# The state's part of w and the decayed query products formed on VectorE from PSUM

## The chip, the cores and the metric

The kernel runs as one program on all 8 cores of one Trainium2 chip. The metric is the device time in microseconds of the slowest core, the median of several executions. The program keeps all five engines busy: TensorE (PE), VectorE (DVE), ScalarE (ACT), GpSimd (POOL) and SyncE (SP), which issues the DMAs.

## The reference

The reference is a sequence layer. Its first half is a gated delta rule with 8 heads, each with 8 modes, and its second half a two-layer local attention network, which the change does not touch. For each token the delta rule does, per mode and head:

```
S = S * exp(g)                       # decay of the 64x64 state
kv = einsum('mbhk,mbhkv->mbhv', k_t, S)
dv = (v_t - kv) * beta
S = S + k_t[..., :, None] * dv[..., None, :]
o_t = einsum('mbhk,mbhkv->mbhv', q_t, S)
```

q and k are projected, normalised and turned by a rotation that differs per mode. The outputs are summed over the modes with softmax weights.

## The kernel before

A core works on one sequence of 1024 tokens and keeps the outputs of its last 640. The function `delta` cuts the sequence into chunks of C = 128 tokens and the 8 heads into G = 2 groups of L = 4 lanes (one head each). That gives 16 rounds (2 groups times 8 chunks, c = 0 to 7). A round `meets` a state when c > 0, and is `full` when c >= 3: only then outputs are wanted, so queries are needed. It `carries` its state on unless c = 7. Of the 16 rounds 14 meet and 10 are full.

The token-by-token rule is done chunk by chunk: per lane and mode, w = v - (decayed keys with state) is solved against a unit lower triangular 128 x 128 matrix. VectorE inverts its four 32 x 32 diagonal blocks (`take_blocks`, `invert_rows`, `finish_inverses`, which ends in the transpose L1211), one round ahead. TensorE then goes through the four block rows (`times_inverse` L827 and `less_earlier` L810), ScalarE copies each result (L994) and VectorE adds (`add_earlier`, L1218). This is the solve.

The order on each engine is written by hand as a loop over `periods`, with m the round that is solved, n the next and n2 the one after. Every engine's queue runs strictly in the order below; semaphores join them.

- TensorE in a period: keys of m with the state (`with_state`, L800, signals `ks_ps`), for a full m queries with the state (L800, `qs_ps`), `log_decays(n)` (L753 to L759), `keys_with_keys(n)` (L770), the solve of m with projections of n2 between (L735, L743), the new state (L882, L887), the outputs of m for lanes 0 and 1 (L902, L905), `keys_with_queries(n)` for those lanes (L770, `kq_ps`), the same two for lanes 2 and 3, and `turn_keys(n)` (L794).
- VectorE: for a full m `less_state(m)`, then am of n (`decayed_products`, L1152), `take_blocks(n)`, the adds of the solve with `invert_rows(n)` between, ue (L1248), the sums of the query part (L1258), `finish_inverses(n)` (products L1189, sums L1196, transpose L1211).
- ScalarE: copies of keys-with-state from PSUM to w (L1002, `ks_copied`), of queries-with-state (L1016), the exponentials of the decays (L961), the copies of the solve (L994), the state (L1040), the copies of keys-with-queries to qm (`copy_kq`, L967, `kq_copied`) and of the turned keys (`copy_kt`, L973).
- GpSimd: for m with c = 1 or 2 `less_state(m)`; decay of the state (L1106) and of the query part (L1111), `rotate_queries(n)` (L1073, L1076), the weighting of u (L1125), for a full n the product qm = qm * decay (L1130), and `rotate_keys(n2)`.

`less_state` itself is two instructions a lane over 128 x 512: w = w * gate (L561) and w = w + v (L563).

PSUM has one bank pair `ps_main` per lane (`pm`) and only two rooms `ps_front` (`pf`): lanes 0 and 2 share the first, 1 and 3 the second. `take_room(b, read, count)` on TensorE waits until the last use of the room was read, and notes what will tell that its own use was read.

Of the kernel before, what the change touches and what calls it, by code (L numbers as in the profile page):

```python
# [29 lines left out]
L = 4  # L30
# [53 lines left out]
def nth(k, b):  # L84

    return k * L + b + 1
# [465 lines left out]

def less_state(nc, eng, q, m, w_, v_, gate):

    ops = nc.vector if m.full else nc.gpsimd
    eng.wait_ge(q["v_copied"], nth(m.r, L - 1))
    for b in range(L):
        eng.wait_ge(q["ks_copied"], nth(m.k, b))  # L560
        ops.tensor_tensor(w_[b][:], w_[b][:], over(gate[:, b, 0:M], DV), ALU.mult).then_inc(q["ks_scaled"], 1)  # L561
        eng.wait_ge(q["ks_scaled"], nth(m.k, b))
        ops.tensor_tensor(w_[b][:], w_[b][:], times(v_[m.r % 2][:, b, :], M), ALU.add).then_inc(q["w_ready"], 1)  # L563


def delta(nc, t, xt, ident, wh, modew, cs, turn):
# [10 lines left out]
    with ExitStack() as ctx:  # L577
# [7 lines left out]
        def projections(n, b):  # L585
# [25 lines left out]
            for a in (blk_room, inv_room)]  # L611
# [12 lines left out]
              for lanes in am]  # L624
# [10 lines left out]

        names = ("const_in const_b w_in table_in turn_in rows_in proj_ps sumsq_q sumsq norms qk_normed "
                 "v_copied qkT_ps x_copied rot_product kr_ready qr_ready decay_ps "
                 "decay_ready kk_ps am_ready kq_ps kq_copied qm_ready kt_ps kt_copied inv_start blk_ready inv_step "
                 "invt_ready ks_ps ks_copied ks_scaled w_ready ue_ready qs_ps qs_copied qs_scaled qs_summed uw_ready "
                 "o_ps o_ready s_zeroed ds_ps s_decayed s_done o_out norm_step").split()  # L640
        q = {n: sem(n) for n in names}
        gates_in = [sem(f"gates_in{k}") for k in range(2)]
# [72 lines left out]
        def _(pe):  # L715
# [64 lines left out]

            def keys_with_queries(n, lanes):
                for b in lanes:
                    take_room(b, q["kq_copied"], nth(n.f, b))
                    pe.wait_ge(q["qr_ready"], nth(n.f, b))
                    keys_with(b, kr[n.r % 2][b], qr[b], q["kq_ps"])

# [54 lines left out]
            for m, n, n2 in periods:  # L841
# [7 lines left out]
                        with_state(b, kr[m.r % 2][b], q["ks_ps"])  # L849
                if m.full:  # L850
                    for b in range(L):
                        pe.wait_ge(q["ks_copied"], nth(m.k, b))
                        with_state(b, qr[b], q["qs_ps"])
                if n:
                    log_decays(n)
# [57 lines left out]
        def _(act):  # L913
# [47 lines left out]
                    nc.scalar.activation(decay[b][:].rearrange("p m c -> p (m c)"), pf[b][:],  # L961
                                         ACT.Exp).then_inc(q["decay_ready"], 1)

            def copy_kq(n, lanes):
                for b in lanes:
                    act.wait_ge(q["kq_ps"], nth(n.f, b))
                    nc.scalar.activation(qm[b][:].rearrange("p m c -> p (m c)"), pf[b][:],  # L967
                                         ACT.Copy).then_inc(q["kq_copied"], 1)

            def copy_kt(n):  # L970
                for b in range(L):
                    act.wait_ge(q["kt_ps"], nth(n.s, b))
# [23 lines left out]
            for m, n, n2 in periods:  # L996
                if n and not m.meets:
                    decays(n)
                for b in range(L):
                    if m.meets:  # L1000
                        act.wait_ge(q["ks_ps"], nth(m.k, b))
                        nc.scalar.activation(w_[b][:].rearrange("p m v -> p (m v)"), pm[b][:], ACT.Copy)\  # L1002
                          .then_inc(q["ks_copied"], 1)
                    else:

                        act.wait_ge(q["v_copied"], nth(m.r, b))
                        if m.r > 0:
                            act.wait_ge(q["o_ps"], nth(ROUNDS[m.r - 1].f, b))
                        nc.scalar.activation(w_[b][:], times(v_[m.r % 2][:, b, :], M), ACT.Copy)\
                          .then_inc(q["w_ready"], 1)  # L1010
                if m.full:

                    act.wait_ge(q["invt_ready"], m.r + 1)
                    for b in range(L):
                        act.wait_ge(q["qs_ps"], nth(m.f, b))
                        nc.scalar.activation(qs[b].rearrange("p m v -> p (m v)"), pm[b][:],  # L1016
                                             ACT.Copy).then_inc(q["qs_copied"], 1)
                if n and m.meets:
                    decays(n)
                copy_u(m, 0)  # L1020
                copy_u(m, 1)
                if n2:
                    squares_and_values(n2, (0, 1))
                copy_u(m, 2)
                if n2:
                    normalise(n2, (0, 1))
                    copy_x(n2, (0, 1))
                copy_u(m, 3)
                if n2:
                    squares_and_values(n2, (2, 3))  # L1030
                    normalise(n2, (2, 3))
                if m.carries:

                    if m.r == 0:
                        act.wait_ge(q["s_zeroed"], L)
                    for b in range(L):
                        act.wait_ge(q["ds_ps"], nth(m.s, b))
                        for e in range(2):
                            own = slice(e * DK, (e + 1) * DK)
                            cp = nc.scalar.activation(  # L1040
                                state[b][own, :, e, :],
                                pm[b][own, :].rearrange("p (g e v) -> p g e v", g=PAIRS, e=2)[:, :, e], ACT.Copy)
                        cp.then_inc(q["s_done"], 1)
                if n2:
                    copy_x(n2, (2, 3))
                for half in ((0, 1), (2, 3)):
                    if m.full:
                        for b in half:
                            act.wait_ge(q["o_ps"], nth(m.f, b))
                            nc.scalar.activation(inter[:, b, :], pm[b][:, 0:DV], ACT.Copy).then_inc(q["o_ready"], 1)  # L1050
                    if n and n.full:
                        copy_kq(n, half)
                if n and n.carries:
                    copy_kt(n)

        @block.gpsimd
        def _(pool):
# [37 lines left out]
            for m, n, n2 in periods:  # L1095
                gate = gates[m.r % 2]
                pool.wait_ge(gates_in[m.r % 2], 16 * (m.r // 2 + 1))
                if m.meets and not m.full:
                    less_state(nc, pool, q, m, w_, v_, gate)
                for b in range(L if m.meets and m.carries else 0):  # L1100

                    pool.wait_ge(q["ks_copied"], nth(m.k, b))
                    if m.full:
                        pool.wait_ge(q["qs_copied"], nth(m.f, b))
                    flat = state[b][:].rearrange("p g e v -> p (g e) v")
# [14 lines left out]
                if m.full:  # L1120

                    for b in range(L):
# [1 line left out]
                        first = (m.g * L + b) * M  # L1124
                        nc.gpsimd.tensor_tensor(w_[b][:], u_[b], over(modew[:, first:first + M], DV),  # L1125
                                                ALU.mult).then_inc(q["uw_ready"], 1)
                if n and n.full:
                    for b in range(L):
                        pool.wait_ge(q["kq_copied"], nth(n.f, b))
                        nc.gpsimd.tensor_tensor(qm[b][:], qm[b][:], decay[b][:], ALU.mult).then_inc(q["qm_ready"], 1)  # L1130
                if n2:
                    if n2.c == 0:
                        pool.wait_ge(q["table_in"], 16 * n2.g)
# [4 lines left out]
        def _(dve):  # L1138
# [39 lines left out]
            def finish_inverses(n):  # L1178
# [29 lines left out]
                if n.r > 0:  # L1208
# [2 lines left out]
                nc.vector.transpose(invt[:].rearrange("p t u -> p (t u)"),  # L1211
                                    inv_room[:, 0:Q * Q]).then_inc(q["invt_ready"], 1)

            def add_earlier(m, k):
                rows_k = slice(k * Q, (k + 1) * Q)
                for b in range(L):
# [9 lines left out]
            for m, n, n2 in periods:  # L1226
                gate = gates[m.r % 2]
                dve.wait_ge(gates_in[m.r % 2], 16 * (m.r // 2 + 1))
                if m.full:
                    less_state(nc, dve, q, m, w_, v_, gate)  # L1230

                if n:
                    for b in range(L):
# [25 lines left out]
                                                ALU.add).then_inc(q["qs_summed"], 1)  # L1259
                if n:  # L1260
                    finish_inverses(n)


def layer_norm(dve, nc, x, stats, mv, stats_ready, mv_ready, n, apart):
# [706 lines left out]
```

## Time and profile before

| | |
|---|---|
| median of 3 runs | 1940.47 us (1936.64 to 1949.56) |
| span of the profiled execution, slowest core (7) | 1935.8 us |
| spans of the eight cores | 1923.3 to 1935.8 us |
| TensorE busy (matmul) | 1580.1 us, 82% |
| VectorE busy | 1389.9 us, 72% |
| ScalarE busy | 693.1 us, 36% |
| GpSimd busy | 994.8 us, 51% |
| mean granted TensorE clock, core 7 | 0.754 |

Busy times are averages over stages with different limits: setup fills about the first 130 us, the 16 rounds of `delta` run to about 1670 us, the rest is the attention network. What sets a round has to be read from the instructions in order of time. The granted clock is a share of 2.4 GHz; 0.50 is 1.2 GHz.

### The profile page before, as it was taken

The numbers are of one execution on the slowest core, as the hardware profiler recorded it, in microseconds if no ns is written. First come the engines' busy times: TensorE is split into PE (matmuls) and PEld (weight loads), VectorE is DVE, ScalarE is ACT, GpSimd is POOL, SyncE is SP. The second block draws the span as 40 slices with busy tenths as digits, with TensorE's granted clock in tenths as the row PEclk, the third lists the DMA queues.
The fourth block names the chain that finished last, engine by engine and source line by source line (L and its number), as shares of the span: only waits on it lengthen the run. The fifth ranks groups of instructions, "written<-read, shape, count | busy, mean of one in ns | idle before, by whom it ended". The sixth has DMA issues, their size and how long they took to land. (4 is left out here: it accounts for less than half of the span.)

```text
span 1935.8 us, 33747 instructions; the slowest of 8 cores (1923.3 to 1935.8 us)
## 1 busy us (share of the span) xinstructions
PE 1580.1 (82%) x13962; PEld 1398.0 (72%) x13962; DVE 1389.9 (72%) x1568; ACT 693.1 (36%) x1429; POOL 994.8 (51%) x677
## 2 busy tenths in 40 slices
PE   0346689898989898989998998989898987687685
PEld 0224679796979797968888796979797976376474
DVE  7747785969597969695875969796969772554553
ACT  1353142433343333332342434333333222454462
POOL 5316062839384938471553748493938342620521
PEclk9766585867697868675785868786869577898797
DMA  1030000000000000100000000000000002300000
GB/s 33 19 104 5 1 4 1 4 3 3 1 7 2 7 15 7 63 10 1 7 4 1 4 3 3 2 7 2 7 2 5 2 4 69 94 1 1 0 1 8
DMA packets 19161, 24.98 MB, mean 13 GB/s; under 512 B 4528, under 2 KB 15322, under 8 KB 18498
## 3 DMA queue, kind: packets, MB, share of 16 engines
q1 hardware_dynamic: 18146, 22.49, 3.7%
q8 instruction: 113, 1.85, 0.4%
q10 hardware_dynamic: 864, 0.33, 0.1%
q14 instruction: 38, 0.31, 0.1%
HBM read 15.67 MB, written 7.14 MB: 12 GB/s over the span
## 5 line engine op out<-in xcount | busy, mean ns | idle before, releaser
L827 PE MATMUL ps_main<-delta_w,delta_invt 32*32 32x64 f32 x4096 | 368.6, 271 | 10.7 <-DVE delta_w L563 9.2
L994 ACT ACTIVATE delta_u<-ps_main 32x512 f32<-32x512 f32 x256 | 150.7, 589 | 627.7 <-PE ps_main L827 627.7
L827 PEld LDWEIGHTS ps_main<-delta_w,delta_invt 32*32 32x32 f32 x4096 | 354.5, 154 | 19.7 <-issue 18.9
L1218 DVE TENSOR_TENSOR delta_w<-delta_w,ps_main 32x512 f32<-32x512 f32 x192 | 129.8, 686 | 277.8 <-PE ps_main L810 277.0
L810 PE MATMUL ps_main<-delta_u,delta_am 32*32 32x64 f32 (+2 forms) x3072 | 316.3, 299 | 0.0
L810 PEld LDWEIGHTS ps_main<-delta_u,delta_am 32*32 32x32 f32 (+2 forms) x3072 | 306.1, 165 | 13.3 <-issue 13.1
L1073 POOL TENSOR_TENSOR delta_rotated<-delta_xqk,cs 128x1024 f32<-128x1024 f32 x104 | 286.4, 2754 | 16.7 <-ACT delta_xqk L950 11.3
L1062 POOL TENSOR_SCALAR delta_rn<-delta_ss 128x2 f32<-128x2 f32 (+1 forms) x64 | 22.1, 345 | 463.7 <-ACT delta_sq L926 460.8
L770 PE MATMUL ps_front<-delta_kr 64*128 64x128 f32 x1024 | 104.4, 372 | 120.8 <-DVE delta_am L1152 115.7
L1130 POOL TENSOR_TENSOR delta_qm<-delta_qm,delta_decay 128x1024 f32<-128x1024 f32 x40 | 147.2, 3709 | 82.9 <-ACT delta_qm L967 82.8
L770 PEld LDWEIGHTS ps_front<-delta_kr 64*128 64x128 f32 x1024 | 94.0, 274 | 126.8 <-DVE delta_am L1152 121.6
L1171 DVE TENSOR_TENSOR delta_terms<-delta_blk,delta_inv 128x2 f32<-128x2 f32 (+14 forms) x240 | 137.5, 573 | 7.7
L1162 DVE STREAM_TRANSPOSE delta_blk<-delta_am 32x1024 f32<-32x1024 f32 x64 | 124.0, 1937 | 2.0
L1076 POOL TENSOR_TENSOR delta_kr<-delta_rotated 128x512 f32<-128x512 f32 x64 | 122.4, 1913 | 5.0
L1152 DVE SCALAR_TENSOR_TENSOR delta_am<-ps_front,delta_decay 128x1024 f32<-128x1024 f32 x64 | 77.0, 1222 | 41.6 <-PE ps_front L770 41.1
L561 DVE TENSOR_TENSOR delta_w<-delta_w,delta_gates 128x512 f32<-128x512 f32 x40 | 98.5, 2462 | 0.0
L1189 DVE TENSOR_TENSOR delta_qs<-delta_inv,delta_blk 128x2048 f32<-128x2048 f32 x16 | 90.1, 5630 | 0.0
L961 ACT ACTIVATE delta_decay<-ps_front 128x1024 f32<-128x1024 f32 x64 | 65.4, 1029 | 53.7 <-PE ps_front L759 53.6
L1175 DVE TENSOR_REDUCE delta_inv<-delta_terms 128x2 f32<-128x2 f32 (+14 forms) x240 | 78.2, 326 | 8.2
L902 PE MATMUL ps_main<-delta_w,delta_qm 128*128 128x128 f32 x640 | 80.1, 279 | 0.0
L1125 POOL TENSOR_TENSOR delta_w<-delta_u,modew 128x512 f32<-128x512 f32 x40 | 47.1, 1206 | 60.4 <-ACT delta_u L994 60.4
L902 PEld LDWEIGHTS ps_main<-delta_w,delta_qm 128*128 128x128 f32 x640 | 75.9, 195 | 1.1
(287 smaller groups left out, 3026.9 us busy)
## 6 DMA issues: line engine op xcount, KB each, us to landing
scratch_cs_s<-setup_turns SPq DMA_DIRECT2D x1, 2048.0 KB, 12.3
cs<-scratch_cs_s SPq DMA_DIRECT2D x1, 2048.0 KB, 7.8
kept_wqkv<-in_wqkv SPq DMA_DIRECT2D x2, 768.0 KB
wh<-in_Wh SPq DMA_DIRECT2D x2, 640.0 KB, 8.3
scratch_rows_s<-setup_rows SPq DMA_DIRECT2D x2, 640.0 KB
delta_rows<-scratch_rows_s SPq DMA_DIRECT2D x16, 80.0 KB
scratch_o_s<-delta_inter SPq DMA_DIRECT2D x10, 128.0 KB, 1.7
scratch_gate_s<-setup_gate SPq DMA_DIRECT2D x2, 512.0 KB, 4.4
```

Source lines behind the costliest of these rows:

```text
L561: ops.tensor_tensor(w_[b][:], w_[b][:], over(gate[:, b, 0:M], DV), ALU.mult).then_inc(q["ks_scaled"], 1)
L770: mm = nc.tensor.matmul(pfm[b][:, place(i), :], keys[own, i // 2, :], right[own, i // 2, :], start=True, stop=True)
L810: mm = nc.tensor.matmul(pmv[b][rows_k, i, :], am[m.r % 2][b][0:k * Q, place(i), rows_k], u_[b][0:k * Q, i, :], start=True, stop=True)
L827: mm = nc.tensor.matmul(pmv[b][rows_k, i, :], invt[rows_k, :, b * M + place(i)], w_[b][rows_k, i, :], start=True, stop=True)
L902: nc.tensor.matmul(pm[b][:, 0:2 * DV], qm[b][:, place(i), :], twice(w_[b][:, i, :]), start=(i == 0), stop=False)
L994: nc.scalar.activation(u_[b][rows_k], pmv[b][rows_k], ACT.Copy).then_inc(u_copied[k], 1)
L1073: nc.gpsimd.tensor_tensor(rotated[:], x, cs[:, :, b], ALU.mult).then_inc(q["rot_product"], 1)
L1076: nc.gpsimd.tensor_tensor(dst, rotated[:, 0], rotated[:, 1], ALU.add).then_inc(done, 1)
L1130: nc.gpsimd.tensor_tensor(qm[b][:], qm[b][:], decay[b][:], ALU.mult).then_inc(q["qm_ready"], 1)
L1162: nc.vector.transpose(blk[rows_k].rearrange("p t s -> p (t s)"), am4[n.r % 2][rows_k, :, :, rows_k].rearrange("p b m t -> p t (b m)"))\
L1171: nc.vector.tensor_tensor(prod, blk_diag[:, :, i, 0:i].unsqueeze(2).broadcast_to([P, 2, i, i]), inv_diag[:, :, 0:i, 0:i].rearrange("p g j ...
L1218: nc.vector.tensor_tensor(w_[b][rows_k], w_[b][rows_k], pmv[b][rows_k], ALU.add).then_inc(r_ready[k - 1], 1)
```

## The change

`less_state` runs on VectorE in all 14 rounds that meet a state, and reads keys-with-state from PSUM: it multiplies by the gate in place in PSUM and adds v into w in SBUF. ScalarE's copies L1002 are gone. Queries-with-state, which go into the same PSUM banks, now wait for `w_ready`, and the decay of the state on GpSimd for `ks_ps`. The decayed queries qm are one product on VectorE, PSUM times decay, in a new function `decayed_queries` that stands behind `finish_inverses(n)`; ScalarE's copies L967 and GpSimd's products L1130 are gone. The room of keys-with-queries is free when qm is ready. The diff, without the lists of semaphore names:

```diff
-def less_state(nc, eng, q, m, w_, v_, gate):
-
-    ops = nc.vector if m.full else nc.gpsimd
-    eng.wait_ge(q["v_copied"], nth(m.r, L - 1))
+def less_state(nc, dve, q, m, w_, pmv, v_, gate):
+
+    dve.wait_ge(q["v_copied"], nth(m.r, L - 1))
     for b in range(L):
-        eng.wait_ge(q["ks_copied"], nth(m.k, b))
-        ops.tensor_tensor(w_[b][:], w_[b][:], over(gate[:, b, 0:M], DV), ALU.mult).then_inc(q["ks_scaled"], 1)
-        eng.wait_ge(q["ks_scaled"], nth(m.k, b))
-        ops.tensor_tensor(w_[b][:], w_[b][:], times(v_[m.r % 2][:, b, :], M), ALU.add).then_inc(q["w_ready"], 1)
+        dve.wait_ge(q["ks_ps"], nth(m.k, b))
+        nc.vector.tensor_tensor(pmv[b], pmv[b], over(gate[:, b, 0:M], DV), ALU.mult).then_inc(q["ks_scaled"], 1)
+        dve.wait_ge(q["ks_scaled"], nth(m.k, b))
+        nc.vector.tensor_tensor(w_[b][:], pmv[b], times(v_[m.r % 2][:, b, :], M), ALU.add).then_inc(q["w_ready"], 1)
@@ tensor: keys_with_queries
-                    take_room(b, q["kq_copied"], nth(n.f, b))
+                    take_room(b, q["qm_ready"], nth(n.f, b))
@@ tensor: queries with the state
-                        pe.wait_ge(q["ks_copied"], nth(m.k, b))
+                        pe.wait_ge(q["w_ready"], nth(m.r, b))
@@ scalar: copy_kq and its call are removed
-            def copy_kq(n, lanes):
-                for b in lanes:
-                    act.wait_ge(q["kq_ps"], nth(n.f, b))
-                    nc.scalar.activation(qm[b][:].rearrange("p m c -> p (m c)"), pf[b][:],
-                                         ACT.Copy).then_inc(q["kq_copied"], 1)
@@ scalar: the copy of keys-with-state
-                    if m.meets:
-                        act.wait_ge(q["ks_ps"], nth(m.k, b))
-                        nc.scalar.activation(w_[b][:].rearrange("p m v -> p (m v)"), pm[b][:], ACT.Copy)\
-                          .then_inc(q["ks_copied"], 1)
-                    else:
+                    if not m.meets:
@@ gpsimd
-                if m.meets and not m.full:
-                    less_state(nc, pool, q, m, w_, v_, gate)
                 for b in range(L if m.meets and m.carries else 0):
 
-                    pool.wait_ge(q["ks_copied"], nth(m.k, b))
+                    pool.wait_ge(q["ks_ps"], nth(m.k, b))
@@ gpsimd
-                if n and n.full:
-                    for b in range(L):
-                        pool.wait_ge(q["kq_copied"], nth(n.f, b))
-                        nc.gpsimd.tensor_tensor(qm[b][:], qm[b][:], decay[b][:], ALU.mult).then_inc(q["qm_ready"], 1)
@@ vector
+            def decayed_queries(n, lanes):
+
+                for b in lanes:
+                    dve.wait_ge(q["kq_ps"], nth(n.f, b))
+                    if n.f > 0:
+                        dve.wait_ge(q["o_ps"], nth(n.f - 1, b))
+                    nc.vector.tensor_tensor(qm[b][:], pfm[b], decay[b][:], ALU.mult).then_inc(q["qm_ready"], 1)
+
@@ vector
-                if m.full:
-                    less_state(nc, dve, q, m, w_, v_, gate)
+                if m.meets:
+                    less_state(nc, dve, q, m, w_, pmv, v_, gate)
@@ vector, end of the period
                 if n:
                     finish_inverses(n)
+                if n and n.full:
+                    decayed_queries(n, range(L))
```

## Rows read from the trace of the kernel before

**Rows 1.** Timeline of all engines, from round 11 to 12: start, length (us), engine, line.
```profile
1257.35 2.06 PE L770 MATMUL ps_front<-delta_qr,delta_kr 64*128 64x128 f32 x32
...
1263.55 2.06 PE L770 MATMUL ps_front<-delta_qr,delta_kr 64*128 64x128 f32 x32
...
1265.84 3.92 PE L794 MATMUL ps_front<-turn,delta_kr 128*128 128x128 f32 x32 [0.23 <-ACT delta_qm L967]
...
1266.18 6.01 DVE L1189 TENSOR_TENSOR delta_qs<-delta_inv,delta_blk 128x2048 f32<-128x2048 f32 x1
...
1273.17 3.74 PE L800 MATMUL ps_main<-delta_state,delta_qr 128*128 128x128 f32 x32
...
1275.67 1.25 DVE L1211 STREAM_TRANSPOSE delta_invt<-delta_inv 128x1024 f32<-128x1024 f32 x1
...
1276.74 0.38 PE L753 MATMUL ps_front<-delta_laterb,delta_identb 128*128 128x512 bf16 x1
...
1283.45 0.37 PE L770 MATMUL ps_front<-delta_kr 64*128 64x128 f32 x1
...
1284.91 1.16 PE L770 MATMUL ps_front<-delta_kr 64*128 64x128 f32 x16 [0.25 <-ACT delta_decay L961]
...
1292.58 2.36 DVE L1152 SCALAR_TENSOR_TENSOR delta_am<-ps_front,delta_decay 128x1024 f32<-128x1024 f32 x2
...
1297.37 4.02 PE L827 MATMUL ps_main<-delta_w,delta_invt 32*32 32x64 f32 x61
```
**Rows 2.** Waits of TensorE, 150 to 1640 us: total us, times, longest.
```profile
PE ps_front L770 <- DVE delta_am L1152: 115.7, 15, 27.0
```
**Rows 3.** Timeline, F and first solve product, first and last of eight rounds.
```profile
453.50 1.25 DVE L1211 STREAM_TRANSPOSE delta_invt<-delta_inv 128x1024 f32<-128x1024 f32 x1
...
475.45 1.81 PE L827 MATMUL ps_main<-delta_w,delta_invt 32*32 32x64 f32 x15
...
1470.84 1.25 DVE L1211 STREAM_TRANSPOSE delta_invt<-delta_inv 128x1024 f32<-128x1024 f32 x1
...
1494.93 2.25 PE L827 MATMUL ps_main<-delta_w,delta_invt 32*32 32x64 f32 x36
```
**Rows 4.** Timeline, F and am at round 1 (c = 1).
```profile
288.67 1.25 DVE L1211 STREAM_TRANSPOSE delta_invt<-delta_inv 128x1024 f32<-128x1024 f32 x1
...
289.94 2.36 DVE L1152 SCALAR_TENSOR_TENSOR delta_am<-ps_front,delta_decay 128x1024 f32<-128x1024 f32 x2
```
**Rows 5.** Lines of the kernel: times executed, ns min/median/max, first and last start.
```profile
L561 DVE TENSOR_TENSOR delta_w<-delta_w,delta_gates x40: 649/2852/2897, 454.7 to 1579.5; 128x512 f32<-128x512 f32 x40
...
L563 DVE TENSOR_TENSOR delta_w<-delta_w,delta_v x40: 692/1636/1649, 455.4 to 1580.2; 128x512 f32<-128x512 f32 x40
...
L1218 DVE TENSOR_TENSOR delta_w<-delta_w,ps_main x192: 672/685/695, 222.8 to 1615.9; 32x512 f32<-32x512 f32 x192
...
L1152 DVE SCALAR_TENSOR_TENSOR delta_am<-ps_front,delta_decay x64: 1185/1225/1226, 150.8 to 1495.0; 128x1024 f32<-128x1024 f32 x64
...
L1130 POOL TENSOR_TENSOR delta_qm<-delta_qm,delta_decay x40: 2352/3238/5987, 437.6 to 1564.1; 128x1024 f32<-128x1024 f32 x40
```
**Rows 6.** Timeline, TensorE after a long wait, and a slow L753.
```profile
210.04 3.78 PE L770 MATMUL ps_front<-delta_kr 64*128 64x128 f32 x32 [26.97 <-DVE delta_am L1152]
...
1188.18 0.61 PE L753 MATMUL ps_front<-delta_laterb,delta_identb 128*128 128x512 bf16 x1
```
**Rows 7.** Busy us of PE, PEld, DVE, ACT, POOL; granted clock; DMA share, GB/s.
```profile
210.00:214.00 4.00, 3.96 (x35) 3.74 (x36) 2.47 (x3) 0.00 (x0) 0.00 (x0) 0.50 0.02 4
```
**Rows 8.** Timeline, last round: F and the last product of the first step.
```profile
1571.24 1.25 DVE L1211 STREAM_TRANSPOSE delta_invt<-delta_inv 128x1024 f32<-128x1024 f32 x1
...
1583.01 0.31 PE L827 MATMUL ps_main<-delta_w,delta_invt 32*32 32x64 f32 x1
```
**Rows 9.** Timeline, L1189: GpSimd idle, then GpSimd rotating keys.
```profile
200.47 3.68 DVE L1189 TENSOR_TENSOR delta_qs<-delta_inv,delta_blk 128x2048 f32<-128x2048 f32 x1
...
269.01 6.02 DVE L1189 TENSOR_TENSOR delta_qs<-delta_blk,delta_inv 128x2048 f32<-128x2048 f32 x1
```

More of the change, by code:

```diff
@@ L637, in delta @@
                  "v_copied qkT_ps x_copied rot_product kr_ready qr_ready decay_ps "
-                 "decay_ready kk_ps am_ready kq_ps kq_copied qm_ready kt_ps kt_copied inv_start blk_ready inv_step "
-                 "invt_ready ks_ps ks_copied ks_scaled w_ready ue_ready qs_ps qs_copied qs_scaled qs_summed uw_ready "
+                 "decay_ready kk_ps am_ready kq_ps qm_ready kt_ps kt_copied inv_start blk_ready inv_step "
+                 "invt_ready ks_ps ks_scaled w_ready ue_ready qs_ps qs_copied qs_scaled qs_summed uw_ready "
                  "o_ps o_ready s_zeroed ds_ps s_decayed s_done o_out norm_step").split()
@@ L1050, in _ @@
                             nc.scalar.activation(inter[:, b, :], pm[b][:, 0:DV], ACT.Copy).then_inc(q["o_ready"], 1)
-                    if n and n.full:
-                        copy_kq(n, half)
                 if n and n.carries:
@@ L1126, in _ @@
                                                 ALU.mult).then_inc(q["uw_ready"], 1)
-                if n and n.full:
-                    for b in range(L):
-                        pool.wait_ge(q["kq_copied"], nth(n.f, b))
-                        nc.gpsimd.tensor_tensor(qm[b][:], qm[b][:], decay[b][:], ALU.mult).then_inc(q["qm_ready"], 1)
                 if n2:
```

## The prediction

> **What bounds the kernel now.** I read the cores first: all eight lie within 0.7% of each other, so one core stands for all. The profiled span is 1935.8 us; the median of the runs is 1940.5, so I add every difference to both. Then the instructions in order of time around one change of round, because shares of busy time (TensorE 82%, VectorE 72%) do not say which engine sets a round. [rows 1] show such a change, from round 11 to 12, both full. Call F the moment at which the transposed inverse is finished (L1211: 1275.67 + 1.25 = 1276.9). VectorE is never idle for long before F: finish_inverses ends there, its last large product (L1189) from 1266.18. TensorE meanwhile does everything else that the next round needs: the key-query products (L770), the turned keys (L794), keys with state (L800), queries with state (L800 again), the decays (L753 to 1283.5) and half of keys-with-keys. Then it stands: am of the next round (L1152) starts only at 1292.58, F + 15.7, and the solve (L827) at 1297.37, F + 20.4. In between VectorE did only less_state. So the path is F, less_state on VectorE, am, two keys-with-keys, solve, next inverse, next F; TensorE's non-solve work is hidden under it. The waits of TensorE say the same in one line: 115.7 us in 15 waits before L770 for am [rows 2].
>
> The eight rounds c = 3 to 6 of both groups all look so: first L827 at F + 20.7 in the first, F + 22.8 in the last [rows 3]; the eight lie at 20.4 to 22.8, mean 21.9. A round c = 1 or 2 is shorter: less_state is on GpSimd and am starts at F at once (289.94 against 288.67 + 1.25 = 289.92) [rows 4].
>
> **Part 1, less_state on VectorE from PSUM.** Today L561 costs 2852 ns and L563 1636 ns in the median, but 649 and 692 at their smallest [rows 5]; the long ones stand while GpSimd rotates keys. Four lanes give the 15.7 to 17.8 us. An operation of the same width with one operand in PSUM (L1218, 512 elements) took 672 to 695 ns in 192 executions, and L1152 (1024 elements, PSUM) 1185 to 1226 in 64, GpSimd busy or not [rows 5]. So I take 0.69 us for each of the eight instructions, with the gap of 0.03 between them: 4 x 1.43 = 5.7 us. No row shows VectorE writing to PSUM; bounds: 0.65 (the smallest L561) and twice L1218, 1.4, for the four multiplications. The nearest row is L1218, which I take. The gain in a full round is 10 to 12 us, if the inputs are there at F.
>
> For stretched instructions the Trainium skill (SBUF — State Buffer, section "Who interferes with whom") says that a VectorE instruction with two SBUF inputs contends with a GpSimd instruction that reads SBUF, for one shared port pair held for the whole instruction, and one with at most one SBUF input does not. The rows agree: 2852 against 649 with two SBUF inputs, no stretch with one in PSUM. By that rule less_state costs the same 5.7 us.
>
> In c = 1 and 2 nothing covers it: GpSimd did it beside am; now it stands ahead of am in VectorE's order, and keys with state are long ready. 4 rounds x 5.7 = **+22.8 us**.
>
> **Part 2, decayed queries on VectorE.** ScalarE's 40 copies and GpSimd's 40 products (median 3238 ns [rows 5]) go. Neither was on the path. VectorE gets 40 products of 1024 elements from PSUM, 1.22 us by L1152, placed behind finish_inverses, so from F to F + 5.0.
>
> The decisive edit is a wait. keys_with_queries takes the room of ps_front for lanes 2 and 3 only when qm of lanes 0 and 1 is made. Before, ScalarE's copies (L967) gave it free at once: even the products behind the second pair of copies, turn_keys, start at 1265.84 [rows 1], 11 us ahead of F; now VectorE gives it at F + 1.2. TensorE's queue is in order, and behind this wait stand, in order: kq of lanes 2 and 3, turn_keys, keys with state, and in the next period queries with state, log_decays and keys_with_keys. All that was hidden under finish_inverses and less_state now starts behind F. And less_state waits for keys with state.
>
> The chain at full clock, per lane from [rows 1]: kq 1.03 (2.06 for two), turned keys 0.98, state products 0.94, log_decays 1.7 (1276.74 to 1283.5 for four), keys-with-keys 1.16.
> - F + 1.3 to 3.6: kq 2 and 3. qm 2 is done at 3.8, qm 3 at 5.0.
> - turn_keys takes ps_front behind qm 2: 3.9 to 8.0.
> - keys with state 8.0 to 11.7; less_state 9.1 to 14.8.
> - The second part of the edit: queries with state now waits for w_ready, as less_state multiplies in PSUM. Lane 3 ends at 15.8.
> - log_decays 15.8 to 22.8. ScalarE's exponentials follow and am waits for lane 0's keys-with-keys: 24.0.
> - am 0 and keys-with-keys 2 and 3, each freeing the other: L827 at **F + 27.6**.
>
> But TensorE will have stood still: today kq of lanes 2 and 3 starts at 1263.55 [rows 1], now at F + 1.3 = 1278.2, with nothing in between, some 15 us. After an idle time of 26.97 us two lanes of L770 took 3.78 us in place of 2.06, at a granted clock of 0.50 (1.2 GHz) [rows 6, 7]. I take 2 us more for the first products: F + 29.6. The Trainium skill (TensorE: Matmul & The Clock Gate, Part 1) says that the throttled clock is the default and activity releases it; by it this start is slow too, and the trace agrees in its 0.50.
>
> So each of the eight rounds loses 29.6 - 21.9 = 7.7: **+61.3 us**. Bounds: 27.6 (5.7 each, 46) and a chain all at 1.2 GHz, where every product takes about 1.85 times as long: about F + 42 (160 in all). Round 7 (c = 7) has no turned keys, 4.1 less: 25.5, **+4**. Round 15 has neither turned keys nor a next round; today its solve starts lane by lane with less_state, and the first step ends at 1583.3 [rows 8], F + 10.8; new, the lanes start behind the last query product and its copy, at F + 12.5, and end 4 to 7 later (this step at either clock), some 18 in all: **+7**.
>
> **Part 3, GpSimd's time.** Without its 4 x 3.2 us of products it goes straight on to rotate the next keys, that is, during finish_inverses. There L1189 has two SBUF inputs. With GpSimd at it, the wide one took 6.02, without 3.68 [rows 9]; before, only the second pair of L1189 met GpSimd (6.01 at 1266.18 [rows 1]). A rotation of four lanes is 15 us of work and now meets all four L1189: about 2 us more for each of 9 periods (bounds 0 and 3.3): **+18 us**. What is gained, unstretched less_state, is already counted.
>
> The copies taken from ScalarE (40 + 56) cost nothing today and give nothing: ScalarE is 36% busy and waited for TensorE. DMAs are not touched; the row load now waits longer for decay_ps, but is needed a round later.
>
> **Sum.** 22.8 + 61.3 + 4 + 7 + 18 = +113. Span 1935.8 + 113 = 2049; median 1940.5 + 113 = **2054 us**.
>
> **Rivals.**
> 1. Faster or level: TensorE's chain costs no path. Then am starts at F + 5.0 + 5.7, L827 at 15.7, a gain of 6.2 in nine rounds: -56 + 22.8, without any loss from part 3: 1907 us. It needs turned keys, state products and decays to run before F; they would only if the wait for qm were satisfied early, and VectorE's order forbids that. Against parts 1 to 3's other losses (22.8 + 7 + 18 = 48 over nine rounds, 5.3 each) the change pays only where L827 starts before F + 16.6. Chance 0.04. Level within 1% (19 us, L827 at F + 14.5 to 18.7): 0.02.
> 2. The milder case: clock full through the chain, no loss to GpSimd: 22.8 + 46 + 3 + 4 = 76, 2016 us. Chance 0.22.
> 3. The harsher case: TensorE at 1.2 GHz through most of the chain, as log_decays did in round 11, where L753 took 0.61 in place of 0.38 [rows 6], L827 at F + 35: 22.8 + 105 + 10 + 10 + 18 = 166, 2106 us. Chance 0.12.
> 4. Multiplying in place in PSUM is dear (1.4 in place of 0.69): 56 x 0.7 = 40 on top: 2094 us. Chance 0.08.
> My forecast: 0.52.
>
> **How the numbers follow.** The range 2008 to 2106 reaches from the milder case to the harsher. A measurement of this kernel can tell about 1%. Faster by over 1%: 0.04 (rival 1); within 1%: 0.02; slower: 0.94, all others.
>
> **What would show it.** In the profile after: VectorE's L561 and L563 successors at 0.69 us with 56 each; L827 at F + 28 to 31 in c = 3 to 6 and am at F + 5.7 in c = 1 and 2; a TensorE wait of about 15 us, ten times, before kq of lane 2, for qm; L1189 mostly at 6 us. The prediction is wrong if turned keys still run ahead of F, if am does not wait for log_decays, or if the solve itself (35 to 44 us a round today) changes its length with TensorE's clock, which I took as unchanged.

## The result, and the profile after

The changed kernel took 2048.95 us in the median of 4 runs (2025.18 to 2062.46), against 1939.42 before. Two of the four (2048.61 and 2062.46) are slow runs, in which the cores of one die show a lower granted clock and longer spans than those of the other; the other two have a median of 2037 us, and from here on all medians, ratios and differences are of such undisturbed runs alone. The ratio is 1.0485, with a 95% interval of 1.0384 to 1.0586: slower by 94 us (74 to 114), where 113 were forecast. The profiled execution is the shortest of the four: span 2023.4 us on core 2, 87.6 more than the 1935.8 before.

The page after shows every engine less busy than before (TensorE by 21 us, VectorE by 43, ScalarE by 71, GpSimd by 117) and the span longer:

```profile
span 2023.4 us, 33681 instructions; the slowest of 8 cores (2002.2 to 2023.4 us)
## 1 busy us (share of the span) xinstructions
PE 1559.1 (77%) x13962; PEld 1378.3 (68%) x13962; DVE 1346.6 (67%) x1640; ACT 622.6 (31%) x1333; POOL 877.9 (43%) x605
```

VectorE was given 40 products qm and the less_state of 16 more lanes, and is still busy 43 us less than before (1389.9), as less_state is no longer stretched. The 88 us are time in which engines wait, not busy time. The timeline of the same round change as in [rows 1], from round 12 to 13 here (L1170 is L1189 of before, L1192 L1211, L769 L770, L793 L794, L799 L800, L752 L753, L1133 L1152, L826 L827; L1201 is the new product qm):

```profile
1433.12 0.39 PE L904 MATMUL ps_main<-delta_inter,ident 128*128 128x128 f32 x2
...
1437.56 5.83 DVE L1170 TENSOR_TENSOR delta_qs<-delta_inv,delta_blk 128x2048 f32<-128x2048 f32 x1
...
1446.87 1.25 DVE L1192 STREAM_TRANSPOSE delta_invt<-delta_inv 128x1024 f32<-128x1024 f32 x1
...
1448.15 2.36 DVE L1201 TENSOR_TENSOR delta_qm<-ps_front,delta_decay 128x1024 f32<-128x1024 f32 x2
1449.43 3.72 PE L769 MATMUL ps_front<-delta_qr,delta_kr 64*128 64x128 f32 x32 [15.93 <-DVE delta_qm L1201]
...
1453.09 1.16 PE L793 MATMUL ps_front<-turn,delta_kr 128*128 128x128 f32 x8
...
1457.33 3.74 PE L799 MATMUL ps_main<-delta_state,delta_kr 128*128 128x128 f32 x32
...
1458.52 0.70 DVE L560 TENSOR_TENSOR ps_main<-ps_main,delta_gates 128x512 f32<-128x512 f32 x1 [4.09 <-PE ps_main L799]
...
1463.99 1.16 PE L799 MATMUL ps_main<-delta_state,delta_qr 128*128 128x128 f32 x8 [0.17 <-DVE delta_w L562]
1464.99 0.38 PE L752 MATMUL ps_front<-delta_laterb,delta_identb 128*128 128x512 bf16 x1
...
1472.96 1.22 DVE L1133 SCALAR_TENSOR_TENSOR delta_am<-ps_front,delta_decay 128x1024 f32<-128x1024 f32 x1 [9.02 <-PE ps_front L769]
...
1476.74 3.44 PE L826 MATMUL ps_main<-delta_w,delta_invt 32*32 32x64 f32 x57
```

F is 1448.12 here. TensorE stands still for 15.93 us, starts the third key-query product at F + 1.3, and everything that [rows 1] show ahead of F now follows it in one row: turned keys at F + 5, keys with state at F + 9.2, less_state at F + 10.4, last query product at F + 15.9, decays at F + 16.9, am at F + 24.8, L826 at F + 28.6. Before it was F + 20.4 to 22.8. The waits of TensorE, against [rows 2]:

```profile
PE ps_front L769 <- DVE delta_qm L1201: 162.2, 10, 19.4
PE ps_front L769 <- DVE delta_am L1133: 70.9, 14, 27.2
```

The lines that answer to [rows 5], and the large product of [rows 9] (minimum, median, maximum in ns):

```profile
L1201 DVE TENSOR_TENSOR delta_qm<-ps_front,delta_decay x40: 1214/1224/1226, 461.0 to 1656.7; 128x1024 f32<-128x1024 f32 x40
```
```profile
L560 DVE TENSOR_TENSOR ps_main<-ps_main,delta_gates x56: 689/690/700, 287.9 to 1662.4; 128x512 f32<-128x512 f32 x56
```
```profile
L562 DVE TENSOR_TENSOR delta_w<-ps_main,delta_v x56: 690/692/693, 288.6 to 1663.1; 128x512 f32<-128x512 f32 x56
```
```profile
L1170 DVE TENSOR_TENSOR delta_qs<-delta_blk,delta_inv x16: 3796/4870/6031, 190.4 to 1634.0; 128x2048 f32<-128x2048 f32 x16
...
L1170 DVE TENSOR_TENSOR delta_qs<-delta_inv,delta_blk x16: 3673/5833/5998, 200.5 to 1643.1; 128x2048 f32<-128x2048 f32 x16
```

The operations cost what was taken: 0.69 and 1.22 us, and the write into PSUM is not dearer than one into SBUF. Of the 56 multiplications L560 GpSimd worked beside 23 and was idle beside 31, and they took 689 to 700 ns in both cases. And the granted clock in three stretches around this F (columns as in [rows 7]): TensorE idle, the two cold key-query products, the chain.

```profile
1432.80:1448.00 15.20, 0.70 (x7) 0.51 (x5) 15.10 (x7) 0.22 (x1) 14.81 (x6) 0.60 0.04 13
1448.10:1453.00 4.90, 3.57 (x32) 3.49 (x32) 3.60 (x4) 0.00 (x0) 0.24 (x1) 0.50 0.00 0
1453.00:1477.00 24.00, 23.09 (x215) 18.40 (x213) 10.24 (x13) 8.87 (x12) 13.96 (x11) 1.00 0.01 4
```

### The profile page after: what moved, and what is told of

Same layout as the page of the kernel before. It is cut to its first block and busy times, and to the rows that moved or that the text cites. A ratio compares the mean times of both kernels' runs of the same rounds, so it can differ in the third digit from the quotient of the medians.

```text
span 2023.4 us, 33681 instructions; the slowest of 8 cores (2002.2 to 2023.4 us)
## 1 busy us (share of the span) xinstructions
PE 1559.1 (77%) x13962; PEld 1378.3 (68%) x13962; DVE 1346.6 (67%) x1640; ACT 622.6 (31%) x1333; POOL 877.9 (43%) x605
## 5 line engine op out<-in xcount | busy, mean ns | idle before, releaser
L826 PE MATMUL ps_main<-delta_w,delta_invt 32*32 32x64 f32 x4096 | 355.0, 265 | 3.2 <-DVE delta_w L1207 3.1
L826 PEld LDWEIGHTS ps_main<-delta_w,delta_invt 32*32 32x32 f32 x4096 | 342.3, 152 | 11.9 <-issue 10.3
L1060 POOL TENSOR_TENSOR delta_rotated<-delta_xqk,cs 128x1024 f32<-128x1024 f32 x104 | 333.1, 3203 | 17.1 <-ACT delta_xqk L949 11.7
L769 PE MATMUL ps_front<-delta_qr,delta_kr 64*128 64x128 f32 x640 | 58.0, 351 | 163.4 <-DVE delta_qm L1201 162.2
L769 PEld LDWEIGHTS ps_front<-delta_qr,delta_kr 64*128 64x128 f32 x640 | 53.3, 256 | 166.7 <-DVE delta_qm L1201 164.1
L1133 DVE SCALAR_TENSOR_TENSOR delta_am<-ps_front,delta_decay 128x1024 f32<-128x1024 f32 x64 | 76.9, 1220 | 116.9 <-PE ps_front L769 115.7
L769 PE MATMUL ps_front<-delta_kr 64*128 64x128 f32 x1024 | 85.1, 315 | 83.0 <-DVE delta_am L1133 70.9
L1063 POOL TENSOR_TENSOR delta_kr<-delta_rotated 128x512 f32<-128x512 f32 x64 | 144.4, 2257 | 5.0
L769 PEld LDWEIGHTS ps_front<-delta_kr 64*128 64x128 f32 x1024 | 74.1, 218 | 90.3 <-DVE delta_am L1133 77.1
L1152 DVE TENSOR_TENSOR delta_terms<-delta_blk,delta_inv 128x2 f32<-128x2 f32 (+14 forms) x240 | 128.7, 536 | 7.7
L1091 POOL TENSOR_TENSOR delta_state<-delta_state,delta_gates 128x512 f32<-128x512 f32 x48 | 48.9, 1042 | 117.7 <-ACT delta_qs L1005 116.9
L966 ACT ACTIVATE delta_kt<-ps_front 128x512 f32<-128x512 f32 x56 | 33.4, 597 | 199.1 <-PE ps_front L793 199.1
L1170 DVE TENSOR_TENSOR delta_qs<-delta_inv,delta_blk 128x2048 f32<-128x2048 f32 x16 | 84.2, 5265 | 0.0
```

The costliest lines, as they stand in the source:

```text
L769: mm = nc.tensor.matmul(pfm[b][:, place(i), :], keys[own, i // 2, :], right[own, i // 2, :], start=True, stop=True)
L826: mm = nc.tensor.matmul(pmv[b][rows_k, i, :], invt[rows_k, :, b * M + place(i)], w_[b][rows_k, i, :], start=True, stop=True)
L1060: nc.gpsimd.tensor_tensor(rotated[:], x, cs[:, :, b], ALU.mult).then_inc(q["rot_product"], 1)
L1063: nc.gpsimd.tensor_tensor(dst, rotated[:, 0], rotated[:, 1], ALU.add).then_inc(done, 1)
L1152: nc.vector.tensor_tensor(prod, blk_diag[:, :, i, 0:i].unsqueeze(2).broadcast_to([P, 2, i, i]), inv_diag[:, :, 0:i, 0:i].rearrange("p g j ...
L1170: mul = nc.vector.tensor_tensor(prod, left.unsqueeze(2).broadcast_to([P, n_t, n_c, n_j]), right.rearrange("p j c -> p c j").unsqueeze(1).b ...
```

## The experiments

My theory: TensorE's chain behind the wait for qm, placed behind F, costs the time. The main rival: the work moved to VectorE (49 us of products qm and 22 of less_state) costs it, wherever it stands. All ratios are to the kernel before, run on the same chip. The changed kernel itself varied most (its interval is 20 us wide to either side), so a difference to it is uncertain by about as much.

| kernel | us | ratio, 95% interval | L827 after F, c = 3 to 6 |
|---|---|---|---|
| before (three groups) | 1942.5, 1941.7, 1937.5 | | 20.4 to 22.8 |
| changed | 2037 | 1.0485 (1.0384 to 1.0586) | 28.3 to 29.2 |
| p1_all | 1923 | 0.9891 (0.9846 to 0.9937) | 18.7 to 19.3 |
| p2_only | 2005 | 1.0315 (1.0276 to 1.0353) | 27.8 to 28.7 |
| qm_early | 2001 | 1.0294 (1.0253 to 1.0334) | 18.6 to 19.6 |
| p1_nonfull | 1956 | 1.0068 (1.0045 to 1.0092) | 20.3 to 22.8 |
| p1_full | 1903 | 0.9808 (0.9784 to 0.9831) | 18.7 to 19.0 |
| p1_full_reorder | 1896 | 0.9768 (0.9747 to 0.9789) | 13.9 to 14.6 |
| after_hold | 2020 | 1.0436 (1.0375 to 1.0498) | 28.7 to 29.1 |
| all_reorder_hold | 1946 | 1.0035 (1.0014 to 1.0056) | 16.5 to 17.3 |
| wait_alone | 2028 | 1.0460 (1.0437 to 1.0482) | 29.5 to 32.1 |
| after_hold_full | 2007 | 1.0364 (1.0346 to 1.0382) | 28.7 to 29.2 |
| qm_split | 1897 | 0.9787 (0.9772 to 0.9802) | 13.9 to 16.2 |

The last column is read from the timelines, the start of the first L827 less the end of the transpose, for the eight rounds.

### p1_all: part 1 alone

The diff of the change without `decayed_queries`; `copy_kq`, GpSimd's product and `take_room(b, q["kq_copied"], ...)` stay.

> Part 1 alone, in all 14 rounds that meet a state: less_state on VectorE from PSUM, queries with state behind w_ready; the decayed queries stay on ScalarE and GpSimd. Theory (TensorE's chain behind the wait for qm costs the time): turned keys and keys with state lie before F again, so less_state runs at F for 5.4 us, the last query product ends near F + 6.6, log_decays near F + 13.5, L827 near F + 18.5 in place of 21.9 before: 3.4 less in nine rounds, -30 us, and 5.4 more in four rounds, +22. Together -10 to 0 us against before (1930 to 1940). Rival (the work moved to VectorE costs the time, wherever it stands): only the four short rounds add work, +22, full rounds lose 10 to 12 each of stretched less_state: -80 us against before.

Measured: 1923.2 us, 0.9891 (0.9846 to 0.9937), faster by 1.1%, and some 7 us under the expected 1930 to 1940. The two parts of the change pull in opposite directions. In its timeline F is 1373.22 in round 13, the queries with state wait for w_ready of lane 0 and the decays start at F + 7:

```profile
1371.97 1.25 DVE L1204 STREAM_TRANSPOSE delta_invt<-delta_inv 128x1024 f32<-128x1024 f32 x1
1373.25 0.70 DVE L560 TENSOR_TENSOR ps_main<-ps_main,delta_gates 128x512 f32<-128x512 f32 x1
...
1374.73 5.62 PE L799 MATMUL ps_main<-delta_state,delta_qr 128*128 128x128 f32 x32 [2.64 <-DVE delta_w L562]
...
1380.19 0.38 PE L752 MATMUL ps_front<-delta_laterb,delta_identb 128*128 128x512 bf16 x1
...
1391.94 1.23 PE L826 MATMUL ps_main<-delta_w,delta_invt 32*32 32x64 f32 x18
```

L826 at F + 18.7, as the theory has it. The rival's 80 us gain did not come: less_state got 10 to 12 us shorter, but L826 comes only 3 earlier in the mean, as queries-with-state wait for w_ready and the decays stand behind them. In the profiled pair the 16 solves are 11 us shorter in sum (636 against 648), a term that the reckoning put at nothing.

### p2_only: part 2 alone

The diff's edits to `keys_with_queries`, `copy_kq`, GpSimd's product and `decayed_queries`, and nothing of `less_state`.

> Part 2 alone: decayed queries as one product on VectorE behind finish_inverses, less_state as before. Theory: the chain kq 2 and 3, turned keys, keys with state, queries with state, log_decays, keys-with-keys starts at F + 1.3 as in the changed kernel, L827 at F + 28 to 29 in c = 3 to 6, short rounds at F + 5.0. +60 to +80 us against before (about 2010). Rival (VectorE's added work): the products add 10 x 4.9 = 49 us and less_state keeps its stretched 16 to 18 us: +49, L827 near F + 27.

Measured: 2005.4 us, +63. L827 at F + 27.8 to 28.7 in spite of a less_state that still works in SBUF: behind F GpSimd has less to do beside it (the 40 multiplications take 0.69 us in the median, 2.85 before) and it hides behind TensorE's chain. So with part 2 in place part 1 has nothing to gain in full rounds. That is why the parts do not add: -19 and +63 make +44, the whole makes +94. Part 1's gain in the full rounds is 39 us (p1_full below); without it the sum is +83, which lies within the interval of the +94.

### qm_early: the same products, earlier

```diff
                 sums(((mid[:, :, E:HQ], a21[:, :, E:HQ], t11[:, E:HQ, E:HQ]),
                       (mid[:, :, 0:E], a21, t11[:, :, 0:E])), steps - 4)
+                if n.full:
+                    decayed_queries(n, range(L))
...
                     finish_inverses(n)
-                if n and n.full:
-                    decayed_queries(n, range(L))
```

> The changed kernel with the same four products of decayed_queries between the two halves of finish_inverses, some 12 us ahead of F, in place of behind it. Same work on every engine. Theory: the chain starts about 12 us earlier, turned keys and keys with state are done at F, less_state starts at F; L827 near F + 18.5 (28.7 in the changed kernel), finish_inverses about 5 us longer: 9 x 10 - 10 x 5 = 40 us less than the changed kernel, about +55 against before. Rival (the work moved to VectorE): no difference to the changed kernel.

Measured: 2000.6 us, +58 against before, and 37 less than the changed kernel; expected were 55 and 40, and no difference by the rival. The same instructions on the same engines: the place of the wait decides, L826 is back at F + 18.6 to 19.6. What is left is VectorE's 5.4 us longer finish_inverses (29.5 from its first product to F, 24.1 in the changed kernel, in eight of the ten periods), and the short rounds.

This also shows where the rival is right. Against p1_all, the same kernel with the products still on ScalarE and GpSimd, qm_early costs 77 us, and of the 71 us between the two profiles 66 are finish_inverses. Ahead of F VectorE is the engine that sets F, so there the moved work itself is paid for. Behind F the wait is paid for, and part 2 on top of part 1 then costs 114 us (2037 against 1923).

### wait_alone: the wait, and no work

The kernel before with one wait:

```diff
                     if n and n.full:
+                        if half[0] == 2:
+                            pe.wait_ge(q["invt_ready"], n.r + 1)
                         keys_with_queries(n, half)
```

> The kernel before with one wait added on TensorE and nothing else: keys_with_queries of lanes 2 and 3 waits for the next inverse (F). No work is moved or added. Theory (the place of this wait in TensorE's order costs the time, not VectorE's added work): the same chain as in part 2 alone, L827 at F + 27 to 29 in full rounds (20.4 to 22.8 before): 9 x 6 = +55 us and some for the last round, 1995 to 2005, nearly all of part 2's +63. Rival (VectorE's 10 x 4.9 us of products are most of part 2's price): +10 to +20 us.

Measured: 2028.1 us, +91, more than part 2 as a whole. So the rival's +10 to +20 falls: the wait costs this with no work added. The size missed the theory's 55 as well. The timeline (F = 1333.10) shows a part of what my reckoning left out:

```profile
1344.00 1.64 DVE L563 TENSOR_TENSOR delta_w<-delta_w,delta_v 128x512 f32<-128x512 f32 x1
...
1344.96 3.74 PE L800 MATMUL ps_main<-delta_state,delta_qr 128*128 128x128 f32 x32
...
1345.56 2.88 DVE L561 TENSOR_TENSOR delta_w<-delta_w,delta_gates 128x512 f32<-128x512 f32 x1
...
1359.11 4.84 DVE L1154 SCALAR_TENSOR_TENSOR delta_am<-ps_front,delta_decay 128x1024 f32<-128x1024 f32 x4
...
1362.61 1.57 PE L827 MATMUL ps_main<-delta_w,delta_invt 32*32 32x64 f32 x24
```

less_state, in SBUF, starts ten us later than before and still meets GpSimd, which makes its products qm late and rotates behind them: 2.88 and 1.64 us again, am at F + 26, L827 at F + 29.5. The chain and the stretched less_state partly add. In part 2 alone GpSimd has rotated before F and this does not happen. By the two profiles (+93 us) the later start of the solve makes 76 us in nine rounds and the last round 8; the other 15 solves are 24 us longer in sum, and finish_inverses, without GpSimd's products qm beside it, is 20 shorter in sum.

### p1_nonfull and p1_full: part 1 by kind of round

p1_nonfull takes part 1 in the rounds c = 1 and 2 only, p1_full in the ten full ones only (the other kind of round keeps ScalarE's copy and the old `less_state`).

> less_state on VectorE from PSUM only in the four short rounds (c = 1 and 2), everything else as before. Both theories: am at F + 5.4 in place of F in these four rounds, +22 us against before (1.1%), nothing in the others.

> Part 1 only in the ten full rounds; short rounds (c = 1, 2) and the decayed queries as before. Theory: L827 at F + 19 in full rounds as in part 1 everywhere, am at F + 0 in the short ones: part 1 everywhere less its 22 us, about 1903 us (2% under before). Rival (VectorE's work in the short rounds costs nothing, as its 13 us in the measured median against 22 in the reckoning may hint): as part 1 everywhere, 1923.

Measured: 1956.0 us (+13, 1.0068, 1.0045 to 1.0092) and 1902.7 us (-39). In the four short rounds of p1_nonfull am stands at F + 5.4 in place of F. By the medians of p1_all and p1_full, run on different chips, they cost 20.5 us, by their ratios 16, by p1_nonfull itself 13; the reckoning is 4 x 5.4 = 22. The sign and the place are shown, the size lies between.

### p1_full_reorder: what TensorE's order is worth

p1_full, with the decays and half of keys-with-keys ahead of queries-with-state; on ScalarE `decays(n)` stands ahead of the copies L1016.

```diff
+                if n:
+                    log_decays(n)
+                    keys_with_keys(n, (0, 1))
                 if m.full:
                     for b in range(L):
                         pe.wait_ge(q["w_ready"], nth(m.r, b))
                         with_state(b, qr[b], q["qs_ps"])
-                if n:
-                    log_decays(n)
...
-                    keys_with_keys(n, range(L))
+                    keys_with_keys(n, (2, 3))
```

> The same, and on TensorE log_decays and keys_with_keys of lanes 0 and 1 ahead of queries with state, on ScalarE the exponentials ahead of the copies of queries with state. Theory (after less_state is short, TensorE's order behind w_ready is what is left between F and the solve): decays run before and around F, am at about F + 6, L827 at about F + 12 in place of 19: 9 x 7 = 63 us less, about 1840. Rival (TensorE's work itself fills the stretch, as it is one queue): L827 stays at F + 17 to 19, 1895 to 1905.

Measured: 1896.0 us, 7 less than p1_full where 63 were expected. Of the missing 56 us, 43 can be placed. The first L827 came 5 us earlier (F + 13.9), not 7, in nine rounds: 18 us; TensorE's waits name GpSimd's rotated keys, 34.7 us in 21 times. And of these 5 more than half went back in the solve. Over the nine solves of the full rounds ahead of the last one its mean length (first L827 to the last add) is 41.2 us, in p1_full 38.4: 25 us. The same round (c = 4 of the second group) in p1_full and here, columns as in [rows 7]:

```profile
1271.20:1311.40 40.20, 40.02 (x399) 37.90 (x396) 22.41 (x36) 10.18 (x27) 20.81 (x17) 0.58 0.01 2
```
```profile
1259.40:1303.20 43.80, 43.80 (x397) 41.85 (x396) 22.47 (x35) 10.17 (x27) 22.66 (x19) 0.51 0.01 1
```

The same products, fewer us at a higher granted clock (0.58 against 0.51, between 1.2 and 2.4 GHz). TensorE had worked in the 20 us before both solves with no pause longer than 2.66 us (p1_full) and 1.64 us (here); why the clock differs is not settled.

### after_hold and after_hold_full: GpSimd's rotation kept out of finish_inverses

The changed kernel with `pool.wait_ge(q["invt_ready"], n.r + 1)` ahead of `rotate_keys(n2)`; in after_hold_full only where n is full.

> The changed kernel, GpSimd held before it rotates the keys of n2 until F. Theory: GpSimd's rotation during finish_inverses stretches L1189; held back it takes about 20 us in place of 24 in the rounds that meet it, while VectorE's work behind F has one SBUF input and is not touched: 9 x 4 + 5 x 3.5 = 50 us less than the changed kernel, about 1995. Rival (the rotated keys or the decayed state come late and TensorE waits for them instead): no gain, waits of TensorE for GpSimd above 20 us in sum.

> The changed kernel, GpSimd held until F only where the next round is full. finish_inverses 19.4 us in place of 24.1 in these periods, as with the hold everywhere, and the short rounds not later than in the changed kernel except behind a held rotation: L827 of c = 0 in the second group near F + 17. Theory (contention alone, keys not late in full rounds): 9 x 4.6 = 42 less, 8 to 10 back in that one round: about 30 to 35 us under the changed kernel, 2010 to 2018.

Measured: 2020 us (1.0436) and 2007.4 us (1.0364); the changed kernel 2037 (1.0485). With the hold finish_inverses takes 19.4 to 19.5 us in the held periods but one (20.4), and 24.1 without it where the next round is full: the contention costs 4.7 us a period. The wide product in after_hold_full is 3.7 us in the median, against 5.8 above:

```profile
L1172 DVE TENSOR_TENSOR delta_qs<-delta_inv,delta_blk x16: 3673/3686/5985, 200.0 to 1625.6; 128x2048 f32<-128x2048 f32 x16
```

Held everywhere, the rotation is late for the short rounds, where keys-with-keys follow F at once. The first L826 moved from F + 10.4 to F + 17.3 there, and TensorE waited for the keys:

```profile
PE ps_front L769 <- DVE delta_qm L1202: 122.9, 10, 14.8
PE ps_front L769 <- POOL delta_kr L1063: 57.7, 22, 6.6
```

So after_hold gave back most of its gain in these rounds: by ratios it is 10 us under the changed kernel, where 50 were expected, and the intervals overlap, so that no gain is shown. after_hold_full is 30 us under it by medians and 23 by ratios, where 30 to 35 were expected; the two intervals just miss each other. The profiled pair is only 14 us apart: over nine periods finish_inverses is 41 us shorter, and the 16 solves together are 21 us longer (655.6 against 634.6). The round c = 0 of the second group lost nothing more (F + 8.7 in both, where F + 17 was expected).

### all_reorder_hold and qm_split: two attempts at more

all_reorder_hold is p1_all with the reordering and the hold. qm_split is p1_full_reorder with lanes 0 and 1 of the decayed queries on VectorE between the halves of finish_inverses and lanes 2 and 3 left on ScalarE and GpSimd.

> Part 1 in all 14 rounds, TensorE and ScalarE reordered as in the second kernel of this group, GpSimd held as in the third; decayed queries on ScalarE and GpSimd. If the gains add: 1923 - 63 - 9 x 2.5 - 5 x 3.5 = about 1820. In the full rounds GpSimd's product qm still meets the second pair of L1189, so less than 4 us is gained there. If GpSimd becomes late with the state's decay or the keys, 1850 or more.

> Part 1 in the full rounds with the reordering (1896 us), and the decayed queries shared: lanes 0 and 1 on VectorE from PSUM between the halves of finish_inverses, lanes 2 and 3 on ScalarE and GpSimd. If GpSimd's late keys hold L827 at F + 13.9: GpSimd has 7 us less and the keys come earlier, L827 at F + 10 to 11, 9 x 3.4 = 31 less; VectorE has 2.4 more in ten periods, +24, and L1189 meets less of GpSimd. Together 1880 to 1895. Rival (TensorE gives any gain before the solve back by a lower clock in it): 1896 to 1920.

Measured: 1946.2 us, 126 over the expected 1820, and 1896.9 us, level with p1_full_reorder and in the rival's range. In the first GpSimd is late everywhere: 94.1 us of waits of TensorE for its keys in 40 times, the first L826 at F + 16.5 to 17.4 in all rounds but the first and the last. In most full rounds finish_inverses took 22 to 23 us, as before.

```profile
PE ps_front L769 <- POOL delta_kr L1072: 94.1, 40, 6.5
```

In qm_split the first L827 stayed at F + 13.9 to 16.2 though GpSimd had less to do; finish_inverses took 24.0 us in six of the ten full periods (22.7 in p1_full_reorder). It does not tell which of TensorE's work and GpSimd's keys holds L827 there. The best kernels are p1_full_reorder and qm_split, 2.3 and 2.1% faster than before; p1_full, a much smaller edit, has 1.9%.

## Why the prediction held, and where it missed

The forecast was slower, 2054 us in a range of 2008 to 2106; measured were 2037, and +94 against a forecast of +113. (The lower end, 2008, lies 8 under the milder case of 2016, and the prediction gives no reason for it.) By terms, read off the two timelines (differences in the profiled executions, in us):

| term | forecast | measured |
|---|---|---|
| part 1 in c = 1, 2 | 22.8 | 21.3 |
| chain in the eight rounds | 61.3 | 54.3 (means 28.75 and 21.96) |
| round 7 | 4 | 4.0 |
| last round, to its last add | 7 | 7.8 |
| finish_inverses, the ten full periods | 18 | 9.9 |
| first solve of the second group, keys late | none | 4.0 |
| finish_inverses in periods 7 to 9 | none | -5.8 |
| the 15 solves ahead of the last | none | -8.7 |
| the rest | none | 0.9 |
| sum | 113 | 88 |

**The bound.** Right: F, not a share of busy time, sets the round, and the path from F to the solve is where both parts act. wait_alone shows it with one semaphore.

**Part 1.** The price of the operations (0.69) was right to a hundredth, for the write into PSUM too, and they were not stretched. In short rounds am stands at F + 5.4 in place of F + 5.7.

**Part 2.** The steps came as listed: third key-query product at F + 1.3, L827 at F + 28.7 where 29.6 was taken (27.6 at full clock). The two cold products took 3.72 us in place of 2.06 at a granted clock of 0.50, and from F + 5 on the clock was 1.00. Those two products took 1.7 us longer, of the 2 I gave them, and the chain behind came 1.0 to 1.1 late. Round 7 came out right by two errors that cancel: L827 at F + 24.6 and not 25.5, and 20.7 before and not 21.9. wait_alone shows that the wait alone costs this much, and qm_early that it is its place.

**Part 3.** Right in kind, the term was mis-sized. finish_inverses went from 22.5 to 23.9 us in the mean of the nine periods, 1.5 each, where 2 was taken. The sign named for it, L1189 mostly at 6 us, came by half: the wide product of the second pair stayed near 6 (5.83), that of the first went from 3.8 to 4.88. And in the last (c = 6 of the second group, no n2, so nothing to rotate) finish_inverses fell by 3.3, which I had left out. My claim that the delayed work is "needed a round later" was made for the row load, and no engine waits longer for it; what I did not see is that it is false of the rotated keys, which c = 0 of the second group shows: L827 at F + 8.7 where it was 4.7, with keys-with-keys waiting for GpSimd's keys twice, 2.66 and 2.65 us.

**The solve.** I took it as unchanged and named a change with TensorE's clock as a sign that the prediction is wrong. That sign came: this step missed. The solve of round 13 before and after, columns as in [rows 7], 4.8 us shorter at 0.66 than at 0.57:

```profile
1396.06:1435.97 39.91, 39.91 (x397) 38.05 (x396) 22.47 (x35) 10.22 (x27) 19.31 (x15) 0.57 0.00 1
```
```profile
1476.74:1511.88 35.14, 35.14 (x397) 33.42 (x396) 23.72 (x35) 10.20 (x27) 10.96 (x10) 0.66 0.01 2
```

That the forecast survived it is luck in part: single rounds moved by -4.8 to +4.6 us, and the 15 came out only 9 us shorter in sum. Round 0, ahead of any changed instruction, is 2 us of it (39.5 against 41.5), so part of this is the variation of one execution. What else sets the clock of a solve stays open.

**The rivals.** The faster one asked for L827 ahead of F + 16.6 and a TensorE that passes the wait; neither came. The harsher one asked for a chain at 1.2 GHz; L752 took 0.38 us in it, at 1.00. The dear write into PSUM did not come (0.69). The milder one, 2016 us without any loss to GpSimd, falls short: finish_inverses did get longer. VectorE's added work as the cause, the experiments' rival, is refuted by wait_alone for products behind F; ahead of F, by qm_early, it does cost time.

## What to carry to other kernels

A product that frees a buffer is also a signal: before it is moved behind an engine's long chain, list what is queued behind the instruction that waits for the buffer. Here 4.9 us of work on VectorE cost 7 us of path a round because six groups of TensorE's products stood behind it, and the same products placed some 12 us earlier gave 37 us back. That was still 77 us dearer than leaving them on ScalarE and GpSimd: ahead of F VectorE has no time to spare. So neither place on VectorE paid. An edit with two parts is worth timing in parts: one of these two was a gain of 1 to 2%.

## What the runs showed of the hardware

- A VectorE product with one input in PSUM, 128 x 512, takes 0.69 us with its output in PSUM in place (689 to 700 ns, 56 times) as with its output in SBUF (690 to 693), with GpSimd at work beside it or idle. I had kept 1.4 open as a bound.
- The same products of one solve ran in 33.6 us at a granted clock of 0.70 and in 43.8 at 0.51, both in the changed kernel (rounds 11 and 9), and 40.2 at 0.58 in p1_full. TensorE was busy throughout, so a busy engine was not granted its full clock here. Gains elsewhere did not all arrive: 5 us earlier and 2.8 longer a round in p1_full_reorder, 41 us shorter and 21 longer in all in after_hold_full.
- VectorE's finish_inverses, without GpSimd on SBUF beside it, takes 19.4 us, and 24.1 with four rotations: 4.7 us for 14.7 us of GpSimd work, from the four products with two SBUF inputs alone (the sums between them stay at 1.22 and 2.27). It goes both ways: ahead of F = 1448.12 GpSimd's rotation took 25.1 us from start to end, single instructions 5.85 us in place of 2.40.
